# Products of exponentials and values in groups of four units instead of two

## The chip, the cores and the metric

The kernel runs on the 8 cores of one Trainium2 chip. Each core computes 256 of the 2048 rows of the output and repeats for itself what all rows need (keys and values); the cores exchange nothing. The metric is the device time in microseconds of the slowest core. The engines of a core are PE (TensorE, matrix products into eight PSUM banks), DVE (VectorE), ACT (ScalarE), POOL (GpSimd) and SP (SyncE, which issues the DMAs). Each engine takes its instructions in the order in which the program lists them, and waits on semaphores for the others.

## The reference

Four blocks follow each other on `x` (2048 rows, 256 columns), each added to `x` behind a gate: attention over 1601 context rows with 16 heads of 16 columns and a position bias, a quantised linear layer, attention over the same context with 16 heads of 64 columns, and a mixture of 8 experts of which each row takes two.

```python
x = x + tanh(g_xattn[0]) * L0_xattn(layernorm(x), ctx, ...)   # 16 heads x 16, bias by distance
x = x + tanh(g_ffn[0])   * L0_ffn(layernorm(x), ...)          # quantised weights and inputs
x = x + tanh(g_xattn[1]) * L1_xattn(layernorm(x), ctx, ...)   # 16 heads x 64
x = x + tanh(g_ffn[1])   * L1_ffn(layernorm(x), ...)          # 8 experts, top 2
# attention, per head:
scores = einsum('bhqd,bhkd->bhqk', q, k) * scale (+ bias)
attn = softmax(scores); out = einsum('bhqk,bhkd->bhqd', attn, v); out @ w_o
```

## The kernel before

The two attentions are called layer 0 and layer 1. The 1601 keys are cut into 13 tiles of 128. Layer 0 treats 4 heads in an iteration (4 iterations), layer 1 treats 2 heads (8 iterations). A unit is one key tile and two heads: an iteration has 26 units in layer 0 and 13 in layer 1. `n` counts iterations, `u` the units in one, `s` the units of the whole layer.

A unit goes through three engines. `score` on PE writes keys times queries for 2 heads and 256 queries into one of two score banks (L1327 in layer 0; L1335 and L1336, two each, in layer 1). `exponent` on ACT turns the bank into one of eight slots of PB (L633). `weigh` on PE multiplies PB with the values into one bank that collects the iteration (L1356). A score waits until the exponential of two units before is done, since there are two score banks; an exponential waits until the product of eight units before is done.

In layer 0, `weigh` uses 32 columns of the PE array for a head, so that four heads run side by side; in layer 1 it uses 64 columns for a head, two side by side. Scores and the other products use all 128 columns. An fp32 product is two instructions in the trace.

Between the units of iteration n stands the work for others, at places fixed by tables in the code:

- chunks of iteration n+1 (L1277, L1284): all scores of the coming iteration, 400 columns at a time, of which DVE takes only the maxima (`chunk_max`, L867). `plan` says how many follow each unit; layer 1 has two banks for them. When all are read, DVE negates (L883), PE turns (`turn_maxima`, L1298) and ACT writes the row of maxima (L607).
- in layer 1 for n = 1 to 5, the fills of iteration n+2: queries, four pieces of keys and four of values (L1219, L1142), one at each of the units 0, 1, 2, 4, 6, 7, 8, 10 and 12. ACT evacuates them (L567, L584, L595), DVE forms the low halves (L848, L859).
- the end of iteration n-1: ACT copies the collected products at unit 1 (`take_output`, L615), PE sums the denominators (L1366 at unit 4 in layer 0, L1370 at unit 3 in layer 1), DVE takes reciprocals in four pieces at the units from there (L890) and divides (L897, in layer 0 followed by a bias, L901), PE multiplies with the output weights (`output`, L1386, at unit 12 in layer 0 and unit 8 in layer 1), DVE adds to X (L914).
- sums of exponentials in layer 1: DVE begins each (L923), POOL adds the rest (L505); in the last iteration DVE does it all (L951).
- in layer 0, POOL also scales and splits layer 1's weights (L458, L460) and clears the key slots (L465 to L469); in its last iteration PE and ACT compute the first keys of layer 1 (K1_SLOTS).
- in layer 1, ACT and DVE split the weights of one expert in each iteration (L643, L938).

Where the products stand is said by `weighed(s)`: the range of units that PE multiplies after the score, the chunks and the fill of unit s. Before, an odd unit from 3 on takes the two units s-3 and s-2; the rest of an iteration follows in the next one, in layer 0 at unit 1 (two units), in layer 1 at unit 0 (two units) and unit 1 (one unit).

Of the kernel before, what the change touches and what calls it, by code (L numbers as in the profile page):

```python
# [37 lines left out]
PR = 8  # L38
RECS = 4
LAG = 2  # L40
HIGH, LOW, AGAIN, MAXROW = 0, 32, 64, 96
ORDER = [8 * (p % 2) + 2 * (p // 2) + j for p in range(PAIRS) for j in range(2)]
NCOLS = 4 + KC + 4 + PAIRS + KC * NEXP + 2
# [6 lines left out]
class Layer:  # L50


    def __init__(self, n, heads, scale, chunks, turn_at, den_at, out_at):
# [11 lines left out]
        starts = [sum(chunks[:u]) for u in range(self.units + 1)]  # L65
        self.plan = [range(a, b) for a, b in zip(starts, starts[1:])]

    def unit(self, s):

        n, u = divmod(s, self.units)  # L70
        t, j = divmod(u, self.heads // 2)
        return n, u, t, j

    def weighed(self, s):


        n, u = divmod(s, self.units)
        start, odd = s - u, self.units % 2
        if u > LAG:
            return range(s - LAG - 1, s - LAG + 1) if u % 2 else range(0)  # L80
        if n == 0 or u == 2 or (u == 0 and not odd):
            return range(0)
        if not odd:
            return range(start - 2, start)
        return range(start - 3, start - 1) if u == 0 else range(start - 1, start)


def program(nc, a, out):
# [5 lines left out]
    with es:  # L94
# [231 lines left out]
        def fills(l, n):  # L326

            return l == 1 and AHEAD <= n + 2 < PAIRS
# [797 lines left out]
        def _(pe):  # L1126
# [68 lines left out]
            def keys1(p, c, third=None):  # L1195
                c0, w = CHUNKS[c]
                s = p % RING
                cols = slice(p * P, p * P + P)
                last = split_product(fill_bank(p, c)[:, 0:w], [lambda k, W=W: W[:, 0, k, cols] for W in (W1H, W1L)],
                                     [lambda k, X_=X_: X_[:, k, c0:c0 + w] for X_ in (CTH, CTL)],  # L1200
                                     only=None if third is None else range(2 * third, 2 * third + 2))
                if third in (None, 2):
                    last.then_inc(kv_k, 1)

            def values1(p, i, tiles=None):

                cols = slice(p * P, p * P + P)
                bank = fill_bank(p, NCH + i)
                for t in tiles or range(*VTILES[i]):
                    kr = keys(t)  # L1210
                    at = P * (t - VTILES[i][0])
                    last = split_product(bank[0:kr, at:at + P], [lambda k, X_=X_: X_[:, k, t * P:t * P + kr] for X_ in (CTH, CTL)],
                                         [lambda k, W=W: W[:, 1, k, cols] for W in (W1H, W1L)])
                    if t == VTILES[i][1] - 1:
                        last.then_inc(kv_v, 1)

            def queries1(p, half=None):
                for k in range(KC) if half is None else (half,):
                    last = mm(query_bank(p)[:, 0:TC], WQ1[:, k, p * P:p * P + P], YT[:, k, :], start=k == 0, stop=k == KC - 1)  # L1219
                if half in (None, KC - 1):  # L1220
                    last.then_inc(q1_mm, 1)

            def free_fill(p, step):

                p, step = (p, step - 2) if step >= 2 else (p - 1, step - 2 + FSTEPS)
                if p < AHEAD:

                    pe.wait_ge(kv_hi, 2 * NCH * AHEAD)
                    pe.wait_ge(k_copied, len(COPIED))
                    pe.wait_ge(kv_lo, 2 * NCH * AHEAD)  # L1230
                    pe.wait_ge(q1_hi, 4 * AHEAD)
                    pe.wait_ge(q1_lo, 2 * AHEAD)
                    return
                if step == 0:
                    pe.wait_ge(q1_hi, 4 * p + 4)
                    pe.wait_ge(q1_lo, 2 * p + 2)
                elif step <= NCH:
                    pe.wait_ge(kv_hi, 2 * (NCH * p + step))
                    pe.wait_ge(kv_lo, 2 * (NCH * p + step))
                else:  # L1240
                    pe.wait_ge(kv_vout, NCH * p + step - NCH)
# [117 lines left out]
            def denominators(l, n):  # L1359

                if n:

                    pe.wait_ge(x_added[l], n)
                if l == 0:
                    pe.wait_ge(osb_done[l], n + 1)
                    last = mm(EBANK[:, 0:TC], SEL[:, :], OO[:, 0, :], start=True, stop=True)  # L1366
                else:
                    pe.wait_ge(*((d_added, ADDS) if n == L1.iters - 1 else (p_added, ADDS * (n + 1))))
                    for j in range(2):
                        last = mm(EBANK[64 * j:64 * j + 64, 0:TC], ONES[:, 0:64], ACC[:, n % 2, TC * j:TC * j + TC],  # L1370
                                  start=True, stop=True)
                last.then_inc(den_done[l], 1)

            def output(l, n):
                L = LS[l]
                if n == 0:
                    pe.wait_ge(wo_loaded[l], 16)

                last_iter = n == L.iters - 1
                for i in range(NT):  # L1380
                    if i == 0 or last_iter:
                        if last_iter and l == 1:
                            keep_clock(BANK[0], WARM_OUT[i])
                        pe.wait_ge(on_done[l], n + 1 + i)
                    o = SBANK[i][:, 0:E] if last_iter else EBANK[:, E * i:E * i + E]
                    last = mm(o, OO[:, 1, P * i:P * i + P], WO0[:, n, :] if l == 0 else WO1[:, n, :], start=True, stop=True)  # L1386
                    if i == NT - 1 or last_iter:
                        last.then_inc(wo_done[l], 1)

            def attention(l):  # L1390
                L = LS[l]
                total = L.iters * L.units
                for n in range(L.iters):
                    for u in range(L.units):
                        s = n * L.units + u
                        score(l, s)
                        if n and u == L.den_at:

                            denominators(l, n - 1)
                        if n and u == L.out_at:  # L1400
                            output(l, n - 1)
                        for c in L.plan[u] if n + 1 < L.iters else ():
                            chunk(l, n + 1, c)
                        if fills(l, n) and u in FSLOTS:
                            step = FSLOTS.index(u)
                            free_fill(n + 2, step)
                            if step == 0:
                                queries1(n + 2)
                            elif step <= NCH:
                                keys1(n + 2, step - 1)  # L1410
                            else:
                                values1(n + 2, step - NCH - 1)
                        if u == L.turn_at and n + 1 < L.iters:
                            turn_maxima(l, n + 1)
                        if l == 0 and (n, u) in Q0_SLOTS:
                            queries0(Q0_SLOTS[n, u])
                        if l == 0 and n == L.iters - 1 and u == FWT_SLOT:
                            pe.wait_ge(fw_q, 1)
                            turn(FW, BANK[0]).then_inc(fwt_done, 1)
                        if l == 0 and n == L.iters - 1 and u in K1_SLOTS:  # L1420
                            if u == min(K1_SLOTS):
                                pe.wait_ge(w1_low, 4)
                            if K1_SLOTS[u] == 3:

                                pe.wait_ge(kv_hi, 2)
                                pe.wait_ge(kv_lo, 2)
                            keys1(0, K1_SLOTS[u])
                        for v in L.weighed(s):
                            weigh(l, v)
                for v in range(total - 2 - L.units % 2, total):  # L1430
                    weigh(l, v)
                denominators(l, L.iters - 1)
                if l == 0:

                    pe.wait_ge(fwt_evac, 1)
                    pe.wait_ge(kv_hi, 2 * NCH)
                    pe.wait_ge(kv_lo, 2 * NCH)
                    for i in range(2):
                        values1(0, i)
                output(l, L.iters - 1)  # L1440
# [32 lines left out]
            turn_maxima(0, 0)  # L1473
            pe.wait_ge(v0_evac, KT)
            attention(0)

            for kind, i in CHAIN:
# [225 lines left out]
```

## Time and profile before

| what | value |
|---|---|
| median of 3 runs | 434.21 us (434.16 to 435.06) |
| profiled execution: its own time | 434.04 us |
| its span on the slowest core (core 4) | 432.2 us (cores 429.2 to 432.2) |
| PE busy | 403.4 us, 93% |
| DVE busy | 319.1 us, 74% |
| ACT busy | 254.5 us, 59% |
| POOL busy | 157.9 us, 37% |
| mean granted TensorE clock, core 4 | 0.976 |
| L1356, all products of exponentials and values | 48.5 us (values in U) and 43.6 us (values in R) |

Layer 0 runs from 46 to 149 us of the span, layer 1 from 187 to 378 us, and the experts from 387 us to the end. A matrix product's time in the trace is longer than its distance to the next one, since they overlap; what one costs is read from start to start. The chain that ended last goes through PE for 73% of the span.

### The profile page before, as it was taken

The numbers are of one execution on the slowest core, as the hardware profiler recorded it, in microseconds if no ns is written. First come the engines' busy times: TensorE is split into PE (matmuls) and PEld (weight loads), VectorE is DVE, ScalarE is ACT, GpSimd is POOL, SyncE is SP. The second block draws the span as 40 slices with busy tenths as digits, with TensorE's granted clock in tenths as the row PEclk, the third lists the DMA queues.
The fourth block names the chain that finished last, engine by engine and source line by source line (L and its number), as shares of the span: only waits on it lengthen the run. The fifth ranks groups of instructions, "written<-read, shape, count | busy, mean of one in ns | idle before, by whom it ended". The sixth has DMA issues, their size and how long they took to land.

```text
span 432.2 us, 8713 instructions; the slowest of 8 cores (429.2 to 432.2 us)
## 1 busy us (share of the span) xinstructions
PE 403.4 (93%) x3422; PEld 257.6 (60%) x3422; DVE 319.1 (74%) x607; ACT 254.5 (59%) x477; POOL 157.9 (37%) x132
## 2 busy tenths in 40 slices
PE   5979899997999998889999999999999989799997
PEld 4557544443343486545576675766757545488886
DVE  4769788959737587877878978788887879665443
ACT  2653767685387635866767667676675656306442
POOL 1321220069600300339664763547636683000000
PEclk9789999999699999999999999999999999899999
DMA  8948930000000101310312103131021420000000
GB/s 200 224 94 195 289 123 2 2 0 3 0 2 2 40 2 33 104 39 2 99 39 96 40 4 98 39 99 39 2 99 39 124 71 2 0 2 2 2 2 25
DMA packets 14795, 24.57 MB, mean 57 GB/s; under 512 B 1217, under 2 KB 9794, under 8 KB 14722
## 3 DMA queue, kind: packets, MB, share of 16 engines
q1 hardware_dynamic: 14338, 23.73, 20.5%
q8 instruction: 27, 0.44, 0.4%
q10 hardware_dynamic: 416, 0.28, 0.3%
q14 instruction: 14, 0.11, 0.1%
HBM read 18.01 MB, written 0.26 MB: 42 GB/s over the span
## 4 chain that ended last, share of the span: by engine, by line
PE 73%; DVE 13%; ACT 5%; DMA 4%; issue 4%; SPq 1%; POOL 0%; ACTq 0%; DVEq 0%; POOLq 0%
PE bank L1142 22%; PE bank L1356 16%; PE bank L1335 6%; DVE MX L867 6%; PE bank L1336 5%; PE bank L1284 5%; DMA R<-wv 4%; PE bank L1327 3%; PE bank L1277 3%; ACT PB L633 3%; PE bank L1386 3%; PE bank L1133 2%; PE bank L1219 1%; SPq L339 1%; PE bank L1180 1%
## 5 line engine op out<-in xcount | busy, mean ns | idle before, releaser
L867 DVE TENSOR_REDUCE MX<-bank 128x1 f32<-128x400 f32 (+1 forms) x256 | 133.4, 565 | 47.1 <-PE bank L1284 30.0
L633 ACT ACTIVATE PB<-bank 128x512 f32<-128x512 f32 (+1 forms) x208 | 120.6, 595 | 66.0 <-PE bank L1336 35.5
L505 POOL TENSOR_TENSOR ACC<-ACC,PB 128x512 f32<-128x512 f32 (+1 forms) x77 | 105.9, 1375 | 68.9 <-DVE ACC L923 36.2
L1356 PE MATMUL bank<-PB,U 128*32 128x256 f32 (+2 forms) x520 | 48.5, 395 | 0.1
L1356 PE MATMUL bank<-PB,R 128*64 128x256 f32 (+1 forms) x312 | 43.6, 399 | 0.0
L1335 PE MATMUL bank<-QA,R 128*128 128x256 f16 (+1 forms) x156 | 39.1, 278 | 0.2 <-ACT PB L633 0.2
L1336 PE MATMUL bank<-QB,R 128*128 128x256 f16 (+1 forms) x156 | 38.6, 276 | 0.0
L1277 PE MATMUL bank<-U 128*128 128x400 f16 (+2 forms) x128 | 33.6, 324 | 3.6 <-DVE MX L867 3.5
L1142 PE MATMUL bank<-W1H,CTL 128*128 128x128 f16 (+1 forms) x208 | 36.3, 219 | 0.0
L1142 PE MATMUL bank<-W1L,CTH 128*128 128x128 f16 (+1 forms) x208 | 36.3, 219 | 0.0
L1142 PE MATMUL bank<-W1H,CTH 128*128 128x128 f16 (+1 forms) x208 | 36.3, 219 | 0.0
L848 DVE SCALAR_TENSOR_TENSOR R<-bank,R 64x400 f16<-64x400 f32 (+1 forms) x48 | 27.6, 574 | 8.7 <-ACT R L567 7.4
L1327 PE MATMUL bank<-U 128*128 128x512 f16 (+1 forms) x88 | 32.6, 391 | 0.4
L890 DVE RECIPROCAL REC<-bank 128x64 f32<-128x64 f32 x48 | 24.8, 537 | 10.1 <-PE bank L1366 9.0
L1284 PE MATMUL bank<-R,QA 128*128 128x401 f16 (+1 forms) x96 | 28.9, 335 | 2.5 <-DVE QA L859 1.0
L567 ACT ACTIVATE R<-bank 64x400 f16<-64x400 f32 (+1 forms) x48 | 24.0, 499 | 7.2 <-PE bank L1142 6.1
L1356 PEld LDWEIGHTS bank<-PB,R 128*64 128x64 f32 (+1 forms) x312 | 19.1, 138 | 15.0 <-issue 7.2
L744 ACT ACTIVATE PB<-bank 128x512 f32<-128x512 f32 (+1 forms) x32 | 17.0, 603 | 17.7 <-PE bank L1142 17.7
L1356 PEld LDWEIGHTS bank<-PB,U 128*32 128x32 f32 (+2 forms) x520 | 14.6, 114 | 20.6 <-issue 13.4
L1335 PEld LDWEIGHTS bank<-QA,R 128*128 128x128 f16 (+1 forms) x156 | 15.4, 99 | 18.8 <-issue 12.9
L584 ACT ACTIVATE R<-bank 128x512 f32<-128x512 f32 (+1 forms) x24 | 12.1, 514 | 20.8 <-PE bank L1142 20.8
L449 POOL TENSOR_SCALAR U<-ACC 96x512 f16<-96x512 f32 x6 | 3.8, 634 | 54.9 <-ACT ACC L526 54.9
(194 smaller groups left out, 804.7 us busy)
## 6 DMA issues: line engine op xcount, KB each, us to landing
S<-w SPq DMA_DIRECT2D x14, 512.0 KB, 6.0
R<-R SPq DMA_DIRECT2D x12, 200.1 KB, 3.1
U<-W1H SPq DMA_DIRECT2D x6, 200.1 KB, 4.1
U<-ctx_t SPq DMA_DIRECT2D x3, 400.0 KB, 9.3
R<-wk SPq DMA_DIRECT2D x1, 1024.0 KB, 8.8
R<-wv SPq DMA_DIRECT2D x1, 1024.0 KB, 11.8
WQ<-wq SPq DMA_DIRECT2D x1, 1024.0 KB, 13.8
WO<-wo SPq DMA_DIRECT2D x1, 1024.0 KB, 16.3
```

The costliest lines, as they stand in the source:

```text
L505: nc.gpsimd.tensor_tensor(out=ACC[0:kr, n % 2, :], in0=ACC[0:kr, n % 2, :], in1=PB[0:kr, s % PR, :], op=ALU.add).then_inc(p_added, 1)
L633: nc.scalar.activation(PB[0:kr, s % PR, :], SBANK[s % 2][0:kr, :], ACT.Exp, scale=L.scale).then_inc(exp_done[l], 1)
L848: nc.vector.scalar_tensor_tensor(out=KAB[s][rows, 1, j, c0:c0 + w], in0=bank[rows, 0:w], scalar=1 / WSCALE, in1=KAB[s][rows, 0, j, c0:c0 + ...
L867: nc.vector.tensor_reduce(MX[:, i, qt, ch:ch + 1], MBANK[l][c % len(MBANK[l])][:, 0:w], axis=AX.X, op=ALU.max).then_inc(mx_reduced[l], 1)
L890: nc.vector.reciprocal(REC[:, at], EBANK[:, at]).then_inc(rec_done[l], 1)
L1142: last = mm(o, lhs[x](k), rhs[y](k), start=i == 0, stop=i == len(steps) - 1)
L1277: last = mm(o[:, after:w], QP[:, p, at], KP[:, p, c0 + after:c0 + w], start=True, stop=True)
L1284: last = mm(o[:, 0:w], QA[:, s, at], KAB[s][:, 0, j, c0:c0 + w], start=True, stop=True)
L1327: last = mm(o[0:kr, :], KP[:, p, kt], QP[:, p, :], start=True, stop=True)
L1335: mm(o[0:kr, cols], KAB[r][:, 0, j, kt], QA[:, r, cols], start=True, stop=False)
L1336: last = mm(o[0:kr, cols], KAB[r][:, 1, j, kt], QB[:, r, cols], start=False, stop=True)
L1356: last = mm(OBANK[rows, 0:TC], v, PB[0:kr, s % PR, TC * j:TC * j + TC], start=t == 0, stop=t == KT - 1)
```

## The change

The range of units at each place is now looked up in a table that the layer's constructor builds. The units of an iteration are cut into groups: the last group has two units, the others four, and the first what is left. In layer 0 (26 units) the cuts are 0, 4, 8, 12, 16, 20, 24, 26; in layer 1 (13 units) they are 0, 3, 7, 11, 13. A group stands LAG = 2 units behind its last one: in layer 0 at units 5, 9, 13, 17, 21, 25 and at unit 1 of the next iteration, in layer 1 at units 4, 8, 12 and at unit 1 of the next iteration. At the end of a layer the last two units follow the loop.

```diff
+GROUP = 4
...
+        cuts = [0] + list(range(self.units - 2 - GROUP * ((self.units - 3) // GROUP), self.units, GROUP)) + [self.units]
+        self.groups = {n * self.units + b - 1 + LAG: range(n * self.units + a, n * self.units + b)
+                       for n in range(self.iters) for a, b in zip(cuts, cuts[1:])}
...
     def weighed(self, s):
-        n, u = divmod(s, self.units)
-        start, odd = s - u, self.units % 2
-        if u > LAG:
-            return range(s - LAG - 1, s - LAG + 1) if u % 2 else range(0)
-        if n == 0 or u == 2 or (u == 0 and not odd):
-            return range(0)
-        if not odd:
-            return range(start - 2, start)
-        return range(start - 3, start - 1) if u == 0 else range(start - 1, start)
+        return self.groups.get(s, range(0))
...
-                for v in range(total - 2 - L.units % 2, total):
+                for v in range(total - 2, total):
                     weigh(l, v)
```

Only PE's order changes. In the pieces below, lines of the changed kernel stand four lower than in the kernel before (L1352 is L1356, L1382 is L1386).

PE in a middle iteration of layer 1, around unit 8, before: the end of unit 7's value fill (L1142), its products (PB with values), the score of unit 8 (QA, QB with keys R), the output (OO with WO) and a chunk (U with QA).

```order
L1142 MATMUL bank<-W1H,CTL 128x128
L1356 MATMUL bank<-PB,R 64x256 x4
L1335 MATMUL bank<-QA,R 128x256
L1336 MATMUL bank<-QB,R 128x256
L1335 MATMUL bank<-QA,R 128x256
L1336 MATMUL bank<-QB,R 128x256
L1386 MATMUL bank<-WO,OO 128x256 x2
L1284 MATMUL bank<-U,QA 128x400
```

The same place in the changed kernel:

```order
L1138 MATMUL bank<-W1H,CTL 128x128
L1331 MATMUL bank<-QA,R 128x256
L1332 MATMUL bank<-QB,R 128x256
L1331 MATMUL bank<-QA,R 128x256
L1332 MATMUL bank<-QB,R 128x256
L1382 MATMUL bank<-WO,OO 128x256 x2
L1280 MATMUL bank<-U,QA 128x400
```

The two units that stood between the fill of unit 7 and the output of unit 8 are gone from there.

PE in the same iteration of the changed kernel, from the last value fill of unit 8 to the chunks of unit 9:

```order
L1138 MATMUL bank<-W1H,CTL 128x128
L1352 MATMUL bank<-PB,R 64x256 x8
L1331 MATMUL bank<-QA,R 128x256
L1332 MATMUL bank<-QB,R 128x256
L1331 MATMUL bank<-QA,R 128x256
L1332 MATMUL bank<-QB,R 128x256
L1280 MATMUL bank<-U,QA 128x400 x2
```

Four units (two instructions each in this list) now stand behind unit 8's fill, where there were none.

PE in the last iteration of layer 1 around the output, before:

```order
L1336 MATMUL bank<-QB,R 128x256
L1386 MATMUL bank<-WO,OO 128x256 x2
L1335 MATMUL bank<-QA,R 128x256
L1336 MATMUL bank<-QB,R 128x256
L1335 MATMUL bank<-QA,R 128x256
L1336 MATMUL bank<-QB,R 128x256
L1356 MATMUL bank<-PB,R 64x256 x4
```

And in the changed kernel:

```order
L1332 MATMUL bank<-QB,R 128x256
L1382 MATMUL bank<-WO,OO 128x256 x2
L1352 MATMUL bank<-PB,R 64x256 x8
L1331 MATMUL bank<-QA,R 128x256
L1332 MATMUL bank<-QB,R 128x256
L1331 MATMUL bank<-QA,R 128x256
L1332 MATMUL bank<-QB,R 128x256
```

Units 3 to 6 have moved behind the output; before, units 0 to 5 stood ahead of it.

## Rows read from the trace of the kernel before

**Rows 1.** Busy time of each engine, share of the span, instructions.

```profile
PE 403.4 (93%) x3422; PEld 257.6 (60%) x3422; DVE 319.1 (74%) x607; ACT 254.5 (59%) x477; POOL 157.9 (37%) x132
```

**Rows 2.** Busy time by stage, iteration 4 of layer 1 (stage, length, engines, clock).

```profile
283.97:310.77 26.80, 26.80 (x239) 17.81 (x237) 21.95 (x37) 17.89 (x35) 14.97 (x12) 1.00 0.20 55
```

**Rows 3.** Timeline of PE: start, length, line, output<-inputs, count.

```profile
288.36 0.33 PE L1142 MATMUL bank<-CTH,W1L 128*128 128x401 f16 x1
288.62 0.65 PE L1356 MATMUL bank<-PB,R 65*64 65x256 f32 x4
289.21 0.28 PE L1335 MATMUL bank<-QA,R 128*128 128x256 f16 x1
...
291.96 0.34 PE L1284 MATMUL bank<-U,QA 128*128 128x400 f16 x1
292.23 1.08 PE L1356 MATMUL bank<-PB,R 128*64 128x256 f32 x8
293.25 0.28 PE L1335 MATMUL bank<-QA,R 128*128 128x256 f16 x1
```

**Rows 4.** Timeline of DVE, iteration 4: first, middle and last of the row.

```profile
290.02 0.57 DVE L867 TENSOR_REDUCE MX<-bank 128x1 f32<-128x401 f32 x1 [0.53 <-PE bank L1284]
...
295.69 0.57 DVE L867 TENSOR_REDUCE MX<-bank 128x1 f32<-128x400 f32 x1
...
301.35 0.42 DVE L897 TENSOR_TENSOR OO<-OO,REC 128x256 f32<-128x256 f32 x1
```

**Rows 5.** Busy time by stage, from unit 2's reduce to the divide.

```profile
290.02:301.77 11.75, 11.75 (x99) 7.26 (x98) 11.28 (x21) 8.60 (x16) 7.62 (x6) 1.00 0.20 58
```

**Rows 6.** Timeline of PE: units 0, 2, 5, the output, the next iteration.

```profile
283.97 0.27 PE L1335 MATMUL bank<-QA,R 128*128 128x256 f16 x1
...
289.65 0.33 PE L1284 MATMUL bank<-U,QA 128*128 128x401 f16 x1
...
295.32 0.33 PE L1284 MATMUL bank<-U,QA 128*128 128x400 f16 x1
...
301.92 1.04 PE L1386 MATMUL bank<-WO,OO 128*128 128x256 f32 x4
...
310.77 0.27 PE L1335 MATMUL bank<-QA,U 128*128 128x256 f16 x1
```

**Rows 7.** Timeline of DVE and PE at the outputs of iterations 6 and 7.

```profile
348.97 1.31 DVE L897 TENSOR_TENSOR OO<-OO,REC 128x256 f32<-128x256 f32 x1
...
350.33 0.70 PE L1386 MATMUL bank<-WO,OO 128*128 128x256 f32 x2 [0.69 <-DVE OO L897]
...
369.47 1.13 PE L1386 MATMUL bank<-WO,OO 128*128 128x256 f32 x4 [2.14 <-DVE OO L897]
...
371.26 1.98 PE L1356 MATMUL bank<-PB,R 128*64 128x256 f32 x8
```

**Rows 8.** Timeline of PE and ACT in layer 0: scores and exponentials.

```profile
102.93 0.39 PE L1327 MATMUL bank<-U 128*128 128x512 f16 x1
...
103.36 1.09 ACT L633 ACTIVATE PB<-bank 128x512 f32<-128x512 f32 x2 [0.19 <-PE bank L1327]
...
129.89 0.60 PE L1327 MATMUL bank<-U 128*128 128x512 f16 x2
...
133.46 0.39 PE L1327 MATMUL bank<-U 128*128 128x512 f16 x1
```

**Rows 9.** Timeline of POOL, DVE and PE: the long wait in layer 0.

```profile
104.63 2.17 POOL L460 TENSOR_TENSOR W1L<-R,W1H 128x1024 f16<-128x1024 f32 x1
...
104.85 3.47 DVE L901 TENSOR_SCALAR OO<-OO,COLS 128x256 f32<-128x256 f32 x1
...
108.85 0.52 PE L1277 MATMUL bank<-U 128*128 128x400 f16 x1 [3.29 <-DVE MX L867]
```

**Rows 10.** Busy time by stage, granted clock third from the end.

```profile
107.79:114.60 6.81, 5.75 (x25) 2.50 (x26) 4.42 (x9) 1.19 (x2) 6.52 (x6) 0.50 0.00 0
```

**Rows 11.** Line L901 in the whole span: least, middle, most ns.

```profile
L901 DVE TENSOR_SCALAR OO<-OO,COLS x5: 286/353/3469, 78.7 to 152.5; 128x256 f32<-128x256 f32 x3, 128x128 f32<-128x128 f32 x2
```

## The prediction

> **What bounds the kernel now.** I read the busy table first, then the busy time by stage, then the timelines of PE and DVE inside one iteration. The table has PE at 93% and DVE at 74% [rows 1]. By stage, PE is busy for all of the 26.80 us of a middle iteration of the second layer [rows 2]; five such iterations (n = 1 to 5) stand one behind the other, about 134 us of the 432.2. In the last one (n = 7) PE stands still for 2.14 us at its output [rows 7], so something else ends there.
>
> A busy PE there is not all multiplying. In the PE timeline the product of one unit and of two units can be compared [rows 3]. With two units, a 400-column chunk starts at 291.96, the product at 292.23 and the next score at 293.25: 1.29 us, of which 0.17 is the chunk's own (288.36 is likewise the last of a row of such matmuls, 0.17 apart). So two units cost 1.12 us. With one unit: 288.36 to 289.21, less 0.17, is 0.68. The second unit therefore costs 0.43, and 0.26 (1.12 less 0.86) is paid once per group, however many units are in it. So a group of three costs 1.55 and one of four 1.98.
>
> Nor is PE alone at the limit. From the reduce of unit 2's chunk at 290.02 to the end of the divide (L897, 301.35 + 0.42 = 301.77) DVE's rows follow each other without a wait [rows 4], 11.28 us busy out of 11.75 in 21 instructions [rows 5]; what is missing is the small gap between neighbours. The output product (L1386), which needs the divide, starts at 301.92 [rows 6], 0.15 after it. So PE and DVE reach unit 8 together, and whoever is made faster alone waits for the other.
>
> **The change part by part.** There are 106 groups before: 13 in each iteration of the first layer and 7 in each of the second, less those that touch the one behind them at the end of a layer. Afterwards there are 58. That removes 48 switches, and at 0.26 each 12.5 us of PE's time. No instruction is added and none removed; exponentials, chunks, fills and DVE's order stay. What moves is where PE pays for the products.
>
> Middle iterations, second layer. Before output (unit 8) there are now groups at units 0, 1, 3, 5 and 7 with 2, 1, 2, 2 and 2 units; afterwards at units 1 and 4, with 2 and 3. PE's own time to the output falls by 1.12 - 0.43 + 1.12 - 1.55 + 1.12 + 1.12 = 2.50 us, and behind it rises by 2 x 1.98 - 2 x 1.12 = 1.72. Were nothing else in the way, an iteration would save 0.78. But DVE's row starts only when unit 2's chunk is scored: 289.65 - 1.12 + 0.43 = 288.96, 0.69 earlier than before. Unit 5's chunk (295.32 before [rows 6]) comes at 295.32 - 1.12 + 0.43 - 1.12 + 1.55 = 295.06, because the three units of unit 4 stand ahead of it; its reduce can begin 0.37 later (as 289.65 to 290.02), at 295.43, where DVE would have taken it at 295.69 - 0.69 = 295.00. DVE waits 0.43 and is then only 0.26 earlier. The divide ends at 301.51 and the output starts 0.05 behind it (350.33, against 348.97 + 1.31 [rows 7]), at 301.56. PE is there at 301.92 - 2.50 = 299.42 and loses 2.1 us, part of it already at unit 7's second chunk, whose bank DVE has not read. Behind that wait stand unit 8's chunks, a value fill and the four-unit product, and for them DVE, ACT and the next iteration wait in turn. Start to output: 17.59 instead of 17.95; output to the next iteration: 8.85 + 1.72 = 10.57 instead of 8.85 [rows 6]. Sum 28.16 against 26.80: +1.36, five times +6.8. Bounds per iteration: -0.78, if no DVE wait appears, and +2.25, if the divide also takes the 1.31 us of iteration 6 instead of 0.42. I take +1.36, as the rows of iteration 4 are all of this very loop.
>
> The fixed price has a rule behind it: the Trainium skill, TensorEngine Tiling (Array Packing), section Tiling Modes, says that changing the tiling mode drains TensorE. The trace agrees: the products use 64 of 128 columns, scores and chunks all 128, and each entry and exit costs. By that rule alone the change is a gain; it is the third rival.
>
> Iterations 0 and 6 of the second layer have chunks but no fills, and DVE ends them. In iteration 0, five groups with ten units become three with eleven: -0.52 + 0.43. In iteration 6 the output already waits for the divide [rows 7]. I take 0 for both (bounds -0.8 and +1.4 each).
>
> Last iteration. PE waits at the output for the divide, which ends a DVE chain that began with expert weights; groups before it cost nothing. Behind it stood units 6 to 12 in three groups, 7 x 0.43 + 3 x 0.26 = 3.79; now units 3 to 12 in two, 10 x 0.43 + 2 x 0.26 = 4.82. That is +1.0, of which 0.2 comes back because DVE starts earlier: +0.8 (bounds -0.5, and +2.6 if the clock is at half for a second such stretch: the same eight rows take 1.98 at 371.26 and 1.08 at 292.23).
>
> First layer, last iteration. There are no chunks between scores, so ACT sets the pace: six units from 129.89 to 133.46 are 2.38 us per four [rows 8]. With two score banks PE can be two scores ahead. A score's exponential begins 0.43 after it (102.93 to 103.36), and two take 1.09. Behind a product of four, ACT is idle; it gets its first score at T, begins at T + 0.43 and ends near T + 1.0, the third score starts at T + 1.1, the fourth at T + 1.6, and the product (0.3 to enter, 1.0 to run and leave) ends at T + 2.9. So about +0.5 per bare group; with the key fills or the output in between, ACT has other work and PE too, and less is lost. Over six groups I take +1.6 (bounds 0 and 3.0).
>
> First layer, iterations 0 to 2. Six groups before unit 14 become three, worth up to 0.75 per iteration where PE ends; but DVE's chunks follow without gaps later, and at units 20 to 25, again without chunks, one bubble of 0.4 comes. I take -0.3 over all three (bounds -2.2 and +1.2).
>
> Sum: 6.8 + 0 + 0.8 + 1.6 - 0.3 = 8.9. Against the profiled execution's own 434.04 (its span is 432.2, 1.8 lies around it) that is 442.9; the median of the runs, 434.21, is 0.2 higher, so 443.0 to 443.1. I say 443.0, its own range 440 to 446.
>
> **The rivals.**
> First, the long wait in the first layer goes. L901 at 104.85 takes 3.47 us; the middle one of its five runs takes 0.353 [rows 11]. It starts 0.22 after POOL's L460 (104.63), and PE waits till 108.85 [rows 9]; then the granted clock is 0.50 for 6.81 us [rows 10]. If it were issued 0.3 earlier against POOL, it would slip in ahead of L460; that saves 3.1 and up to 3 of the clock: 437. For it: the group of unit 3 before the denominators is gone, which brings the divide forward by up to 0.5. Against: the bubble at unit 21 holds it back by 0.4 against POOL's chain. The Trainium skill, SBUF — State Buffer, section Who interferes with whom, says that whoever issues first keeps the shared pair and the other is blocked; the row agrees.
>
> Second, the divide of the middle iterations falls behind a POOL addition, as in iteration 6 (1.31 against 0.42): 5 x 0.89 = 4.5 more, 447.5. The exponential that releases that addition ends only about 0.3 behind the divide's start by my count, so it is near.
>
> Third, the other side: only the switches count. Then 434.2 - 12.5 = 421.7, or up to 433 if part of the waits stays. It decides if DVE's row between unit 2 and the divide is shorter than I read by more than 2.1 us; nothing in rows 4 and 5 can be shortened, as each piece there is work.
>
> Fourth, the new stalls (0.9 at unit 7, 1.2 at unit 8) lower the granted clock in each middle iteration as the 2.1 us stall did at 370. At 1.6 each that is 8 more: 451. Against: the stall of 0.7 at 350.33 lowered nothing.
>
> **How the numbers follow.** Forecast 0.57, first rival 0.12, second 0.12, third 0.08, fourth 0.07, no change that can be measured 0.04 (within 0.2%, which is what a measurement of this kernel can tell). The range takes in the forecast with nearly all of the first two rivals, 436.5 to 448.5. Faster 0.08, same 0.04, slower 0.88.
>
> **What would show it.** Right: five iterations of about 28.2 us; in each, a PE wait at the output for DVE's divide; DVE's row from unit 2 to the divide still near 11.7 us plus one short wait at unit 5; a group of four at 1.98. In the last iteration, ten units of products behind the output. Wrong: the middle iterations at 26.0 with PE busy throughout (third rival), L901 at 0.35 (first), or a divide of 1.3 us in each iteration (second). If iterations come out at 28.2 but the total does not, the first layer is where my sum fails.

## Result and the profile after

The changed kernel is slower: it takes 1.0224 times the time of the kernel before, with a 95% interval of 1.0201 to 1.0246. On 434.2 us that is 443.9 us; the forecast of 443.0 is 1.0203. (Four of the changed kernel's ten runs, 455.0 to 456.4 us, and one of the runs before, 484.8, fell into a slower state, in which cores of one die show a lower granted clock, and the ratio leaves them out.) The profiled run took 442.97 us, with a span of 441.1 on core 0; before, the slowest core had 432.2. In the changed kernel the divide is L893, a chunk L1280 and the reduce of a chunk L863; in the experiments every line stands one higher than in the changed kernel. Rows are of core 0, those of the kernel before of core 4, where nothing else is said.

First the busy table of the changed kernel, and the chain of waits by engine:

```profile
PE 398.1 (90%) x3422; PEld 262.3 (59%) x3422; DVE 312.8 (71%) x607; ACT 251.6 (57%) x477; POOL 161.8 (37%) x132
...
PE 63%; DVE 19%; ACT 6%; issue 5%; DMA 4%; POOL 2%; SPq 1%; ACTq 0%; POOLq 0%; DVEq 0%
```

Against [rows 1] PE is busy 5.3 us less, and yet the span is 8.9 us longer: PE stands idle for 43.0 us where it was 28.8. In the chain PE's share was 73% and DVE's 13%; now they are 63% and 19%.

Next the busy time by stage, changed kernel, iteration 4 of layer 1 and three stretches of it (length, then PE, PEld, DVE, ACT, POOL busy, the granted clock, DMA share and rate):

```profile
289.55:317.80 28.25, 26.62 (x238) 18.16 (x237) 20.92 (x36) 17.67 (x34) 15.56 (x12) 1.00 0.18 52
300.21:306.92 6.71, 5.14 (x53) 3.77 (x51) 6.05 (x12) 4.71 (x8) 5.26 (x6) 1.00 0.24 61
306.92:312.99 6.07, 6.01 (x57) 4.26 (x57) 2.35 (x5) 1.40 (x3) 1.25 (x2) 1.00 0.01 3
```

This is the same iteration as [rows 2], 28.25 us for 26.80. The second row runs from unit 4's group to the output, with no product between: PE has 5.14 us of work, DVE 6.05 of 6.71. The third runs from the output over the group of four at unit 8 to unit 10's chunk: PE is full, DVE has 2.35 us of work in 6.07. DVE's work has not grown; it is bunched, with PE waiting for it in one half and DVE waiting for PE in the other.

The waits themselves stand in PE's timeline (changed kernel, same iteration; the bracket is the idle time before, and what ended it):

```profile
298.76 1.52 PE L1352 MATMUL bank<-PB,R 128*64 128x256 f32 x12
...
303.89 0.34 PE L1280 MATMUL bank<-U,QA 128*128 128x400 f16 x1 [0.67 <-DVE MX L863]
...
306.92 1.13 PE L1382 MATMUL bank<-WO,OO 128*128 128x256 f32 x4 [0.91 <-DVE OO L893]
307.89 0.50 PE L1280 MATMUL bank<-U,QA 128*128 128x400 f16 x2
...
309.66 1.95 PE L1352 MATMUL bank<-PB,R 128*64 128x256 f32 x16
...
312.99 0.34 PE L1280 MATMUL bank<-U,QA 128*128 128x400 f16 x1
```

A bracket counts from the modelled end of the matmul before. From start to start, less the columns of the matmul before, PE loses 0.83 us at unit 7's second chunk (303.89), 1.07 at the output (306.92) and 0.22 at unit 10's chunk (312.99, after a score at 312.66). Behind its wait the output itself is also longer, 0.97 us up to the chunk at 307.89. Before it was 0.87, from 301.92 [rows 6] to the chunk behind it:

```profile
302.79 0.50 PE L1284 MATMUL bank<-U,QA 128*128 128x400 f16 x2
```

Without these 2.22 us the iteration would be 26.03, so the three switches fewer are worth 0.77 us, 0.26 each, the price that the prediction read from [rows 3].

DVE's timeline beside it, up to the divide (L893) and to the next rows:

```profile
301.03 0.57 DVE L863 TENSOR_REDUCE MX<-bank 128x1 f32<-128x400 f32 x1 [0.42 <-PE bank L1280]
301.63 1.18 DVE L844 SCALAR_TENSOR_TENSOR R<-bank,R 64x400 f16<-64x400 f32 x2
...
304.21 0.98 DVE L863 TENSOR_REDUCE MX<-bank 128x1 f32<-128x400 f32 x2
305.23 1.18 DVE L844 SCALAR_TENSOR_TENSOR R<-bank,R 64x400 f16<-64x400 f32 x2
306.44 0.43 DVE L893 TENSOR_TENSOR OO<-OO,REC 128x256 f32<-128x256 f32 x1
308.26 1.06 DVE L863 TENSOR_REDUCE MX<-bank 128x1 f32<-128x400 f32 x2 [1.39 <-PE bank L1280]
...
312.36 1.59 DVE L863 TENSOR_REDUCE MX<-bank 128x1 f32<-128x400 f32 x3 [2.38 <-PE bank L1280]
```

DVE waits 0.42 at unit 5's chunk and then runs without a gap to the divide's end at 306.87; the output starts at 306.92. Behind it DVE waits 1.39 and 2.38 us for PE; in the kernel before these waits were 1.39, 0.40 and 0.84.

Layer 0 shows the same with ACT in DVE's place. In the table of waits by line over 46.9 to 186 us before and 47.6 to 187 after (total us, times, longest), the scores' rows are, before:

```profile
PE bank L1321 <- ACT PB L633: 1.9, 6, 0.7
```

and after, under L1317 (the same line) and L1323 (before, L1327 has no row of 0.2 us or more):

```profile
PE bank L1323 <- ACT PB L629: 3.5, 10, 0.5
...
PE bank L1317 <- ACT PB L629: 0.9, 3, 0.6
```

The lengths of the stages, from the first exponential or score of each to that of the next (before on core 4, after on core 0; in each kernel they are the same on all cores within 0.2 us except where said):

| stage | forecast of the change | before | after |
|---|---|---|---|
| layer 0, iterations 0, 1 | about 0 | 23.43, 25.83 | 23.57, 25.85 |
| layer 0, iteration 2 (28.7 to 29.7 before by core, 26.9 to 29.6 after) | -0.3 with the two above | 29.5 | 28.1 |
| layer 0, last, up to layer 1 | +1.6 | 61.0 | 62.1 |
| layer 1, n = 0 | 0 | 16.8 | 17.4 |
| layer 1, n = 1; n = 2 to 5 each | +1.36 each | 26.9; 26.8 | 28.4; 28.3 |
| layer 1, n = 6 | 0 | 20.1 | 19.8 |
| layer 1, n = 7 up to its denominators (18.5 or 20.0 before, 19.3 to 20.9 after) | +0.8 | 20.0 | 20.9 |

### The profile page after: what moved, and what is told of

Its sections match the earlier page's. It is cut to its first block, busy times and chain, and to the rows that moved or that the text cites. A ratio compares the mean times of both kernels' runs of the same rounds, so it can differ in the third digit from the quotient of the medians.

```text
span 441.1 us, 8713 instructions; the slowest of 8 cores (437.7 to 441.1 us)
## 1 busy us (share of the span) xinstructions
PE 398.1 (90%) x3422; PEld 262.3 (59%) x3422; DVE 312.8 (71%) x607; ACT 251.6 (57%) x477; POOL 161.8 (37%) x132
## 4 chain that ended last, share of the span: by engine, by line
PE 63%; DVE 19%; ACT 6%; issue 5%; DMA 4%; POOL 2%; SPq 1%; ACTq 0%; POOLq 0%; DVEq 0%
PE bank L1138 20%; PE bank L1352 15%; DVE MX L863 8%; DMA R<-wv 4%; PE bank L1331 4%; ACT PB L629 4%; PE bank L1280 4%; PE bank L1323 3%; PE bank L1332 3%; PE bank L1382 3%; DVE R L844 3%; PE bank L1273 2%; DVE REC L886 2%; PE bank L1129 2%; POOL ACC L501 1%
## 5 line engine op out<-in xcount | busy, mean ns | idle before, releaser
L863 DVE TENSOR_REDUCE MX<-bank 128x1 f32<-128x400 f32 (+1 forms) x256 | 132.5, 564 | 59.1 <-PE bank L1280 43.4
L501 POOL TENSOR_TENSOR ACC<-ACC,PB 128x512 f32<-128x512 f32 (+1 forms) x77 | 109.9, 1428 | 73.1 <-DVE ACC L919 35.3
L1352 PE MATMUL bank<-PB,U 128*32 128x256 f32 (+2 forms) x520 | 41.7, 386 | 0.1
L1352 PE MATMUL bank<-PB,R 128*64 128x256 f32 (+1 forms) x312 | 40.2, 398 | 0.0
L1323 PE MATMUL bank<-U 128*128 128x512 f16 (+1 forms) x88 | 33.3, 388 | 4.4 <-ACT PB L629 3.5
L844 DVE SCALAR_TENSOR_TENSOR R<-bank,R 64x400 f16<-64x400 f32 (+1 forms) x48 | 27.6, 575 | 10.0 <-ACT R L563 8.7
L1280 PE MATMUL bank<-R,QA 128*128 128x401 f16 (+1 forms) x96 | 29.3, 336 | 5.0 <-DVE MX L863 3.3
L1352 PEld LDWEIGHTS bank<-PB,R 128*64 128x64 f32 (+1 forms) x312 | 20.9, 140 | 13.9 <-issue 5.5
L1352 PEld LDWEIGHTS bank<-PB,U 128*32 128x32 f32 (+2 forms) x520 | 17.5, 114 | 15.9 <-issue 5.9
L580 ACT ACTIVATE R<-bank 128x512 f32<-128x512 f32 (+1 forms) x24 | 12.1, 514 | 25.9 <-PE bank L1138 25.9
```

The costliest lines, as they stand in the source:

```text
L501: nc.gpsimd.tensor_tensor(out=ACC[0:kr, n % 2, :], in0=ACC[0:kr, n % 2, :], in1=PB[0:kr, s % PR, :], op=ALU.add).then_inc(p_added, 1)
L844: nc.vector.scalar_tensor_tensor(out=KAB[s][rows, 1, j, c0:c0 + w], in0=bank[rows, 0:w], scalar=1 / WSCALE, in1=KAB[s][rows, 0, j, c0:c0 + ...
L863: nc.vector.tensor_reduce(MX[:, i, qt, ch:ch + 1], MBANK[l][c % len(MBANK[l])][:, 0:w], axis=AX.X, op=ALU.max).then_inc(mx_reduced[l], 1)
L1280: last = mm(o[:, 0:w], QA[:, s, at], KAB[s][:, 0, j, c0:c0 + w], start=True, stop=True)
L1323: last = mm(o[0:kr, :], KP[:, p, kt], QP[:, p, :], start=True, stop=True)
L1352: last = mm(OBANK[rows, 0:TC], v, PB[0:kr, s % PR, TC * j:TC * j + TC], start=t == 0, stop=t == KT - 1)
```

## Experiments

The theory: nothing is wrong with a group of four as such. It costs where the stretch between two groups holds more work for DVE (in layer 0, where no other cuts were run, for ACT) than it has time, and where a consumer, the output, stands at the end of that stretch. The main rival: a burst of four starves the other engines wherever it stands. A table `CUTS` with a list per layer stands in place of `GROUP = 4` in these kernels; a number in it is where a group of units begins, and a group fires two units behind its last. Four runs (layer 0 alone, layer 1 alone, groups of four with the later output, the earlier cuts) have no interval; they are read against 434.2.

**Groups of four in layer 0 alone.**

```
-GROUP = 4
+CUTS = ([0, 4, 8, 12, 16, 20, 24, 26], [0, 2, 4, 6, 8, 10, 12, 13])
...
-        cuts = [0] + list(range(self.units - 2 - GROUP * ((self.units - 3) // GROUP), self.units, GROUP)) + [self.units]
+        cuts = CUTS[n]
```

> Groups of four in layer 0 alone, pairs in layer 1 as in the kernel before. Theory (the loss is layer 1's: its output multiplies come due before the divide is ready): layer 0 brings about +1 us by the stages of the changed kernel (+0.2, +0.1, some -1 to 0, +1.1), so 434 to 436 us, and layer 1's middle iterations are back at 26.8 us. Rival (groups of four also win what their fewer switches save, and layer 1 hides it): 24 switches less at 0.26 us in layer 0 make 428 us.

Measured 435.18 us. Layer 0's stages are those of the changed kernel (23.6, 25.9, 62.1), layer 1's those of before (16.8, 26.9, 26.8, 20.1). So layer 0 costs about 1 us, and its saved switches bring nothing on balance: the rival of this run, 428 us, falls.

**Groups of four in layer 1 alone.**

```
+CUTS = ([0, 2, 4, 6, 8, 10, 12, 14, 16, 18, 20, 22, 24, 26], [0, 3, 7, 11, 13])
```

> Groups of four in layer 1 alone, pairs in layer 0 as in the kernel before. Theory: layer 1 holds nearly the whole loss, five middle iterations at +1.5 us each, +0.6 in the first, -0.3 in the seventh, +0.8 in the last: about +8.5 us, 442 to 444 us. Rival (the two layers' losses hang together, through the clock or the buffers that layer 0 hands over): less than 440 us here.

Measured 443.47 us, with layer 1's stages at 17.4, 28.4, 28.3 and 19.8. The two layers' losses, 1.0 and 9.3, make 10.3 against 9.7 by the ratio, and each layer's stages are the same with the other changed or not; so the rival of this run, that the two layers' losses hang together, falls.

**The output one unit later**, groups as in the changed kernel, and as its control the pairs of before with the same later output:

```
-    L1 = Layer(1, 2, D1 ** -0.5, [2, 2, 1, 1, 1, 1, 1, 2, 2, 2, 1], 11, 3, 8)
+    L1 = Layer(1, 2, D1 ** -0.5, [2, 2, 1, 1, 1, 1, 1, 2, 2, 2, 1], 11, 3, 9)
```

> The changed kernel with layer 1's output multiplies one unit later, behind the group of four of unit 8. Theory (TensorE arrives at the output 1.07 us before the divide, and 0.83 us early at unit 7's second chunk): the wait at the output goes, a middle iteration falls from 28.25 to about 27.2 us, the whole to about 437.5 us (436 to 440). Rival (the bursts of four themselves leave VectorE and ScalarE without work and the time is lost wherever the output stands): the wait shows at another place, the iteration stays at 28.0 to 28.4 us, the whole at 442 to 445 us.

> The kernel before, in pairs, with layer 1's output multiplies one unit later: the control for the run of groups of four with the later output. Theory: in the middle iterations of pairs TensorE doesn't wait at the output, so they stay at 26.8 us; only the last iteration, whose output waits 2.3 us for the divide, and the seventh, whose output waits 0.85 us, gain: 1.5 to 3 us, 431 to 433 us. Rival (the later output is worth an iteration's microsecond whatever the groups): middle iterations of 26.0 us or less, 428 us or less.

Measured 435.9 us with groups of four and 431.66 with pairs (0.9934 of before, 0.9910 to 0.9958). First the groups of four, by stage and in PE's timeline:

```profile
286.21:313.66 27.45, 26.52 (x239) 18.08 (x237) 21.00 (x37) 17.78 (x34) 14.77 (x12) 1.00 0.17 54
```

```profile
300.55 0.34 PE L1281 MATMUL bank<-U,QA 128*128 128x400 f16 x1 [0.67 <-DVE MX L864]
...
303.22 0.22 PE L1139 MATMUL bank<-W1H,CTH 128*128 128x128 f16 x1 [0.20 <-DVE R L845]
304.65 1.95 PE L1353 MATMUL bank<-PB,R 128*64 128x256 f32 x16
306.97 1.03 PE L1383 MATMUL bank<-WO,OO 128*128 128x256 f32 x4
```

The output has no bracket any more: the group of four, 1.95 us, stands ahead of it and gives the divide its time. The wait at unit 7 is unchanged, and PE now reaches the value fill (L1139) before DVE has written its input, 0.37 us from start to start; so an iteration takes 27.45 us and not 27.2, a small miss. The total is better than the 436 to 440 expected, as the last iteration gains too, from 19.3 or 20.9 to 16.5.

With pairs the middle iterations stay as they were, and the gain is in the seventh (18.7 for 20.1) and the last (18.1 for 18.5 or 20.0), where the output's wait of 2.14 us [rows 7] shrinks to 0.62:

```profile
283.55:310.34 26.79, 26.79 (x239) 17.81 (x238) 21.95 (x37) 17.88 (x35) 14.94 (x12) 1.00 0.20 55
```

```profile
367.81 1.13 PE L1383 MATMUL bank<-WO,OO 128*128 128x256 f32 x4 [0.62 <-DVE OO L894]
```

So the 0.8 us per middle iteration that the later output gives the groups of four was a wait that these groups had made.

**The divide one unit earlier**, in the changed kernel with the output at unit 8:

```
-    L1 = Layer(1, 2, D1 ** -0.5, [2, 2, 1, 1, 1, 1, 1, 2, 2, 2, 1], 11, 3, 8)
+    L1 = Layer(1, 2, D1 ** -0.5, [2, 2, 1, 1, 1, 1, 1, 2, 2, 2, 1], 11, 2, 8)
```

> The changed kernel with layer 1's denominators, reciprocals and divide one unit earlier (the divide at unit 6, ahead of unit 7's chunk maxima and 1.2 us of other work in VectorE's queue); the output stays at unit 8. Theory (TensorE waits at the output only because the divide stands at the end of a stretch in which VectorE is full): the 1.07 us wait at the output goes, the 0.83 us wait at unit 7's second chunk stays or grows by up to 0.4 us, since VectorE has the divide to do ahead of it: a middle iteration of 27.2 to 27.6 us, the whole 437 to 440 us. Rival (VectorE's total between units 4 and 8 is the bound, the order in its queue is nothing): the iteration stays at 28.0 to 28.4 us, the whole at 442 to 445 us.

Measured 439.31 us (1.0097, 1.0069 to 1.0125). PE's timeline of a middle iteration, 27.71 us long:

```profile
303.09 0.34 PE L1281 MATMUL bank<-U,QA 128*128 128x400 f16 x1 [1.15 <-DVE MX L864]
...
305.04 1.03 PE L1383 MATMUL bank<-WO,OO 128*128 128x256 f32 x4
```

The output doesn't wait, but unit 7's chunk waits 1.31 us from start to start for 0.83: the divide now stands ahead of the reduce that this chunk waits for. And the divide takes 1.08 us there for 0.43, as it falls behind an addition of POOL and ends 0.28 behind that. DVE, then POOL:

```profile
303.06 1.08 DVE L894 TENSOR_TENSOR OO<-OO,REC 128x256 f32<-128x256 f32 x1
```

```profile
302.59 1.27 POOL L502 TENSOR_TENSOR ACC<-ACC,PB 128x512 f32<-128x512 f32 x1
```

It is so in every middle iteration (1.07 to 1.40 us). About half of the 1.07 comes back, and the iteration is 0.1 above the range expected. So the order in DVE's queue chooses where PE waits; what the earlier divide would bring without that addition in its way is not shown.

**Cuts one unit earlier**, groups of 2, 4, 4 and 3 units at units 3, 7, 11 and 1; pairs in layer 0:

```
+CUTS = ([0, 2, 4, 6, 8, 10, 12, 14, 16, 18, 20, 22, 24, 26], [0, 2, 6, 10, 13])
```

> Groups of up to four in layer 1, cut two units earlier or one unit earlier: two units at unit 3, four at units 7 and 11, three at unit 1 of the next iteration; pairs in layer 0. Nine units' products stand ahead of the output again, as in the kernel before, and not six. Theory (the place of the cuts costs, not their size): no wait at the output, a middle iteration takes 26.4 to 26.8 us, the whole 431 to 434.5 us. Rival (bursts of four cost by themselves): a middle iteration of 27.5 us or more, the whole 438 us or more.

Measured 433.89 us, as before the change, with groups just as large as the changed kernel's. But a middle iteration takes 27.10 us, between the two ranges expected (up to 26.8, or from 27.5):

```profile
283.77:310.87 27.10, 26.37 (x240) 18.23 (x238) 20.91 (x36) 17.66 (x35) 15.54 (x12) 1.00 0.19 54
293.00:299.70 6.70, 6.03 (x57) 4.33 (x55) 6.51 (x14) 5.22 (x9) 5.81 (x6) 1.00 0.01 2
```

```profile
298.10 0.34 PE L1281 MATMUL bank<-U,QA 128*128 128x400 f16 x1 [0.67 <-DVE MX L864]
...
302.04 1.03 PE L1383 MATMUL bank<-WO,OO 128*128 128x256 f32 x4
```

The output's wait is gone, as nine units stand ahead of it (in the changed kernel five, not the six of the expectation) and the group of unit 7 gives the divide time. Unit 7's chunk waits as in the changed kernel, 0.83 us from start to start: from just behind the group at unit 3 to that at unit 7 (293.00 to 299.70) DVE is full, 6.51 of 6.70. The place of the cuts is most of the loss, but the stretch without products remains one.

**A chunk moved out of the full stretch.** The same with one chunk of unit 7 moved to unit 3, ahead of that unit's group; and, in the changed kernel with the later output, one moved from unit 7 to unit 4, likewise ahead of the group there:

```
-    L1 = Layer(1, 2, D1 ** -0.5, [2, 2, 1, 1, 1, 1, 1, 2, 2, 2, 1], 11, 3, 8)
+    L1 = Layer(1, 2, D1 ** -0.5, [2, 2, 1, 2, 1, 1, 1, 1, 2, 2, 1], 11, 3, 8)
```

```
-    L1 = Layer(1, 2, D1 ** -0.5, [2, 2, 1, 1, 1, 1, 1, 2, 2, 2, 1], 11, 3, 9)
+    L1 = Layer(1, 2, D1 ** -0.5, [2, 2, 1, 1, 2, 1, 1, 1, 2, 2, 1], 11, 3, 9)
```

> Layer 1's groups of two, four, four and three (fired at units 3, 7, 11 and 1), pairs in layer 0, and one chunk of the next iteration's scores moved from unit 7 to unit 3. With the chunk at unit 7 a middle iteration took 27.1 us, 0.83 us of it in a wait at unit 7's second chunk for VectorE's maxima. Theory (units 4 to 7 have no products between them, so the chunks there come faster than VectorE takes their maxima; a chunk ahead of the group at unit 3 gives VectorE the time): the wait goes, an iteration takes 26.2 to 26.5 us, the whole 429 to 431 us. Rival (VectorE is behind from unit 3 on, whatever the chunks' places): the wait moves, 26.9 to 27.2 us an iteration, the whole 433 to 434.5 us.

> The changed kernel (groups of four at units 4, 8, 12, two units at unit 1) with the output multiplies at unit 9 and one chunk moved from unit 7 to unit 4, ahead of unit 4's group. With the later output alone a middle iteration took 27.45 us, with waits of 0.83 us at unit 7's second chunk, 0.37 us and 0.23 us behind it. Theory: the 0.83 us goes and the smaller waits stay or shrink: 26.2 to 26.7 us an iteration, the whole 430 to 432.5 us, less than the kernel before. Rival (the cuts at units 4, 8 and 12 leave VectorE too much between them): 27.2 to 27.5 us, the whole 435 to 436.5 us.

The first took 431.33 us (0.9924, 0.9897 to 0.9951), 0.3 above the range, because the gain is in n = 2 to 6 alone: n = 1 stays at 27.0, n = 0 takes 17.0 for 16.4 without the move, and the last 18.6 for 18.1. Its middle iteration by stage:

```profile
281.54:307.94 26.40, 26.34 (x240) 18.09 (x238) 21.01 (x36) 17.55 (x35) 15.56 (x12) 1.00 0.19 56
```

No row of PE there has a bracket; from start to start some 0.4 us of short waits are left, 0.23 of them at unit 10's chunk. These are groups of four, and faster than the pairs of the kernel before. The second was a miss: 437.77 us (1.0055, 1.0011 to 1.0099), slower than without the move. By stage and in PE's timeline:

```profile
289.42:317.03 27.61, 26.51 (x238) 18.08 (x237) 21.01 (x37) 17.77 (x34) 14.95 (x12) 1.00 0.19 53
297.35:307.99 10.64, 9.61 (x97) 6.67 (x94) 9.79 (x19) 6.51 (x12) 9.04 (x7) 1.00 0.18 40
307.99:311.59 3.60, 3.60 (x29) 2.38 (x28) 0.00 (x1) 1.64 (x3) 0.41 (x2) 1.00 0.00 0
```

```profile
297.98 0.34 PE L1281 MATMUL bank<-U,QA 128*128 128x400 f16 x1 [0.29 <-DVE MX L864]
...
306.59 0.22 PE L1139 MATMUL bank<-W1H,CTH 128*128 128x128 f16 x1 [0.74 <-DVE R L845]
```

The 0.83 us at unit 7 went, and came back as 0.46 at unit 4's second chunk and 0.91 at unit 8's fill (start to start). DVE is full from 297.35 to 307.99, ahead of unit 4's group as well as behind it (9.79 of 10.64), and then stands still for 3.60 us while PE does the group of four and the output. With the cut at unit 4 there was no free time at unit 4 to move the chunk into. Iteration 0 lost more by the move, 18.6 us for 17.4. That the changed kernel would gain from any chunk moved ahead of a group was wrong.

**Two versions put together from these.** The moved chunk with the output at unit 9; and five groups of 2, 3, 3, 3 and 2 units with the output at unit 9 and no chunk moved:

```
+CUTS = ([0, 2, 4, 6, 8, 10, 12, 14, 16, 18, 20, 22, 24, 26], [0, 2, 5, 8, 11, 13])
```

> Layer 1's groups fired at units 3, 7, 11 and 1 (two, four, four and three units), one chunk moved from unit 7 to unit 3, and the output multiplies at unit 9; pairs in layer 0. Apart, the moved chunk gave middle iterations of 26.4 us and the later output in pairs saved 1.4 us in the seventh iteration and up to 2 us in the last. Theory: the gains touch different waits and add up in part: middle iterations of 26.2 to 26.5 us, the whole 429.0 to 431.0 us. Rival (the later output hands the bank of the denominators on later and a new wait appears behind it): middle iterations of 26.8 us or more, the whole 432 us or more.

> Layer 1 in five groups of two, three, three, three and two units (at units 3, 6, 9, 12 and 1), the output at unit 9, no chunk moved; pairs in layer 0. Two groups fewer than in pairs, which at 0.23 to 0.26 us each is 0.5 us of TensorE's time per iteration. Theory (a group costs a wait only where the stretch between two groups holds more VectorE work than time; with a group in every third unit no stretch is that long): no wait over 0.3 us, middle iterations of 26.2 to 26.5 us, the whole 429 to 431 us. Rival (any stretch of two units without products puts VectorE behind): a wait at unit 7 or 8 of 0.5 us or more, 26.8 to 27.3 us, the whole 431.5 to 434 us.

The first is the fastest of all, within the range expected: 429.83 us, 0.9893 of before (0.9874 to 0.9912). Its middle iterations take 26.34 us, the seventh 18.8, the last 17.9:

```profile
280.12:306.46 26.34, 26.28 (x239) 18.11 (x238) 21.09 (x37) 17.67 (x35) 13.96 (x11) 1.00 0.18 56
```

The threes took 432.66 us (0.9958, 0.9944 to 0.9972), 26.59 us an iteration, and missed the range: one wait of 0.33 us from start to start (0.17 in the bracket's count) is left at unit 8's fill, and the last iteration takes 18.2 or 19.8. The pairs with the same later output are no slower (431.66).

## Why the prediction held, and where it didn't

- **Middle iterations**, the main term: 28.25 us against 28.16. The path was as forecast: a DVE wait of 0.42 at unit 5's chunk (forecast 0.43), DVE then full up to the divide, PE losing 0.83 at unit 7 and 1.07 at unit 8 (0.9 and 1.2), the four-unit group behind it at 1.98 (309.66 to 311.54 is 1.88, and 0.10 to enter). Start to output came out at 17.37 for 17.59, output to the next iteration at 10.88 for 10.57, two misses that nearly cancel. The first: from unit 5's reduce to the divide's end DVE takes 5.84 us (301.03 to 306.87) and not the 6.08 that the sum took over from before (295.69 to 301.77 [rows 4]). That row was not wholly without a wait: unit 7's reduces began there 0.37 behind their chunk, as the one at 290.02 did that waited for PE. The chunk on PE, then the reduces on DVE, before:

```profile
298.68 0.51 PE L1284 MATMUL bank<-U,QA 128*128 128x400 f16 x2
```

```profile
299.05 1.06 DVE L867 TENSOR_REDUCE MX<-bank 128x1 f32<-128x400 f32 x2
```

The second: the sum lacked the 0.22 us at unit 10, where DVE, idle behind the output, gets three chunks at once, and the 0.10 by which the output is longer behind its wait. The later output and the earlier cuts took the named wait away and left the group's size alone, so here the cause is shown.
- **The price of a group**: 0.26 us from [rows 3]; three fewer gave 0.26 each once the waits are taken off. The same count gives 26.0 us for a middle iteration without waits in all six experiments with groups of four in layer 1 and something else moved (27.45, 27.71, 27.10, 26.40, 27.61 and 26.34 us with them): the saving is always there, and the waits differ. The Trainium skill, TensorEngine Tiling (Array Packing), section Tiling Modes, says that a change of mode drains the array; the trace agrees that each change costs, and the runs show that the gain is only kept where DVE keeps pace (26.34 us against 26.80).
- **n = 0** was forecast at 0 and cost 0.6. The step took the groups' own price alone; new waits came with them (from start to start PE's waits there are 3.4 us for 2.7), one of them PE's for ACT's exponential just ahead of unit 8's group, where no such wait stood before:

```profile
196.64 0.28 PE L1331 MATMUL bank<-QA,R 128*128 128x256 f16 x1 [0.47 <-ACT PB L629]
```

It is 0.64 us from start to start. n = 6 was forecast at 0 and gained 0.3; why was not followed up.
- **Last iteration**: +0.8 forecast, +0.7 to +0.9 between cores with the same granted clock there (18.5 to 19.3 at 1.00; 20.0 to 20.7 or 20.9 at 0.91). The output's wait is still there:

```profile
377.21 1.13 PE L1382 MATMUL bank<-WO,OO 128*128 128x256 f32 x4 [2.13 <-DVE OO L893]
```

- **Layer 0, last iteration**: +1.6 forecast, +1.1 measured on every core, and the same with layer 0 alone changed. The kind was right, a stop of ACT behind a bare group of four and one of PE behind the scores; but only three of the six groups have it in full, 0.64 us each from start to start (130.63, 133.52 and 138.02). PE, then ACT in its wait for the next score:

```profile
130.63 0.88 PE L1323 MATMUL bank<-U 128*128 128x512 f16 x2 [0.47 <-ACT PB L629]
...
133.52 0.39 PE L1323 MATMUL bank<-U 128*128 128x512 f16 x1 [0.47 <-ACT PB L629]
```

```profile
129.97 2.17 ACT L629 ACTIVATE PB<-bank 128x512 f32<-128x512 f32 x4 [0.73 <-PE bank L1323]
```

- **Layer 0, iterations 0 to 2**: -0.3 forecast. The first two lose 0.14 and 0.02. The third differs between cores by as much as 2.7 us with the mean granted clock, and some 0.9 of the 1.5 us between the two cores of the table is the clock (0.88 and 0.94 in this stage). Cores at 0.88 took 29.6 to 29.7 us before and 29.5 to 29.6 after, cores at 0.94 took 28.7 to 28.8 and 28.0 to 28.5: the third iteration gains between 0 and 0.8, not settled more finely. That the saved switches bring next to nothing is shown by the run with layer 0 alone.
- **The rivals.** The long wait of L901, now L897, did not go (least, middle and most ns of its five runs below; on the other cores the most is 3.471 to 3.475 us). The divide was not caught by POOL in the changed kernel's middle iterations (0.43 us); it was, by the mechanism of the second rival, where it was issued one unit earlier (1.08 us). The clock stayed at 1.00 in the middle iterations. "Only the switches count" fell in both layers; in layer 1 it came near to being true (26.34 us against 26.0 without waits) once the cuts, one chunk and the output were moved.

```profile
L897 DVE TENSOR_SCALAR OO<-OO,COLS x5: 286/352/3468, 79.3 to 153.1; 128x256 f32<-128x256 f32 x3, 128x128 f32<-128x128 f32 x2
```

- **The total** came as near as it did partly by luck, since the misses have both signs: the middle iterations together cost 0.6 us more than forecast and n = 0 another 0.6, layer 0's last iteration cost 0.5 less and n = 6 0.3 less.

What stays open: whether layer 0 has cuts that are as good for ACT as units 3, 7 and 11 are for DVE; none were tried.

## To carry over

When steps are batched on an engine to save a fixed price, look at the other engines between the batches, not at their totals: the changed kernel's DVE was busy for 71% of the span and for 6.05 of the 6.71 us ahead of the output. In this kernel it paid to put the batch just ahead of the step that waits for the other engine, and to let work for that engine stand ahead of a batch only where it still has free time there. Once the cuts, one chunk and the output of layer 1 were placed by this, with pairs in layer 0, groups of up to four there went from 2.2% slower to 1.1% faster. Of that 1.1% the later output alone gives the pairs 0.7%, and the two intervals just meet (up to 0.9912, and from 0.9910), so what the groups themselves bring is small.

## Not expected

The long wait of layer 0's L901 has two lengths. With groups of four in layer 1 alone, where this stage of the kernel is as before, the line (there L898) takes 3.47 us on core 0 and 2.10 on core 1. (In the profiles of the two kernels themselves it is 3.47 on every core; over all twelve profiles 8 of 96 cores have 2.10.) DVE and POOL on core 0, then on core 1:

```profile
105.00 2.17 POOL L457 TENSOR_TENSOR W1L<-R,W1H 128x1024 f16<-128x1024 f32 x1
107.11 1.43 POOL L462 MEMSET R<- 128x1604 f32 x1
...
105.22 3.47 DVE L898 TENSOR_SCALAR OO<-OO,COLS 128x256 f32<-128x256 f32 x1
```

```profile
102.42 2.17 POOL L457 TENSOR_TENSOR W1L<-R,W1H 128x1024 f16<-128x1024 f32 x1
104.53 1.58 POOL L462 MEMSET R<- 128x1604 f32 x1
...
102.64 2.10 DVE L898 TENSOR_SCALAR OO<-OO,COLS 128x256 f32<-128x256 f32 x1
```

Both start 0.22 us behind POOL's L457. On core 0 the line ends behind POOL's next instruction too, on core 1 as L457 ends, and there the memset takes 0.15 us longer. The third stage is 29.8 us on core 0 and 27.6 on core 1. The Trainium skill, SBUF — State Buffer, section Who interferes with whom, calls the port pair that these two engines share an exclusive lock; the rows agree that DVE stands still while POOL works. What decides which of them comes next when L457 ends is not settled by these runs.
